# First token group: x loaded first, statistics and transposes in halves, a fused argmax, keys before route

### Which function is being tuned?

```python
xn = _layernorm(x)
# attention
qkv = xn @ W_qkv.T + b_qkv                      # q, k, v
scores = einsum('bqd,bkd->bqk', q, k) / sqrt(128) * M   # M: 0.99 ** (i - j) for i >= j, else 0
att = scores @ v
# experts: every token takes only the one that its router picks
idx = argmax(xn @ router_w.T + router_b)
y_e = relu(relu(xn @ w1_e + b1_e) @ w2_e + b2_e)        # 32 experts, hidden width 32
out = x + att + y_idx
```

### Which lines change?

For group 0 the load of x comes first and the attention weights follow it on the same queue; bias and row weights are issued from ScalarE behind its first activation. Statistics, scale and normalization are done for two halves of the group, and the halves are transposed into two banks. The first half is copied out by ScalarE, the second by VectorE. The argmax of every group takes the logits from PSUM with the bias added and the maximum kept in one operation for each tile of 128 tokens, then compares and weighs in one more for each. The first three hidden blocks are begun product by product instead of block by block, the key products of group 0 go to another bank ahead of the route, the gate is built in two parts, two weight splits move from VectorE to GpSimd and two small bias subtractions from GpSimd to VectorE, and 12 instead of 8 matmuls of ones open the kernel. Waits that are only counted anew are left out below.

```diff
...
-WARM = 8
+WARM = 12
...
+def first(h):
...
+    return slice(h * GT // 2, (h + 1) * GT // 2)
...
+xk_first = [ps_xk[:, 0:GT // 2], ps_y[:, 0:GT // 2]]
...
 @block.sync
 def _(sp):
...
+    sp.dma_start(wattn[:], wattn_d).then_inc(wattn_in, 16)
...
+    def norm_scale_first(h):
+        tiles = slice(h * HT, (h + 1) * HT)
+        wait(pool, eps_ready, h + 1)
+        pool.tensor_tensor(rstd[:, tiles], var_eps[:, tiles], minus_half[:, tiles],
+                           ALU.pow).then_inc(rstd_ready, 1)
...
-    pool.wait_ge(parts_ready, 1)
-    pool.tensor_tensor(bias_rest[:], bias[:], bias_parts[:], ALU.subtract).then_inc(rest_ready, 1)
-    norm_scale(0)
-    pool.wait_ge(parts_ready, 2)
-    pool.tensor_tensor(bias_rest2[0:E, :], bias_rest[0:E, :], bias_parts[0:E, :],
-                       ALU.subtract).then_inc(rest2_ready, 1)
+    norm_scale_first(0)
+    norm_scale_first(1)
+    pool.wait_ge(w1_hi_ready, 1)
+    pool.tensor_tensor(w1_lo[:, 0:W1_FIRST], w1[:, 0:W1_FIRST], w1_hi[:, 0:W1_FIRST].bitcast(F32),
+                       ALU.subtract).then_inc(w1_lo_ready, 1)
...
+    pool.wait_ge(w2_hi_ready, 1)
+    pool.tensor_tensor(w2_lo[:, 0:W2_FIRST], w2[:, 0:W2_FIRST], w2_hi[:, 0:W2_FIRST].bitcast(F32),
+                       ALU.subtract).then_inc(w2_first_ready, 1)
...
 @block.scalar
 def _(act):
-    act.dma_start(wattn[:], wattn_d).then_inc(wattn_in, 16)
-    act.dma_start(bias[:], b_d).then_inc(bias_in, 16)
-    act.dma_start(row_w[:, 0:D + E], wvr_d).then_inc(wvr_in, 16)
...
+    act.dma_start(bias[:], b_d).then_inc(bias_in, 16)
+    act.dma_start(row_w[:, 0:D + E], wvr_d).then_inc(wvr_in, 16)
...
+    act.wait_ge(rest_ready, 1)
+    act.activation(bias_parts[0:2 * E, :], bias_rest[0:2 * E, :], ACT.Copy).then_inc(parts_ready, 1)
...
-    act.wait_ge(rest_ready, 1)
-    act.activation(bias_parts[0:2 * E, :], bias_rest[0:2 * E, :], ACT.Copy).then_inc(parts_ready, 1)
...
+    act.wait_ge(xT_mm, 1)
+    act.activation(xT[:, 0:HT, :], xk_first[0], ACT.Copy).then_inc(xT_ready, 1)
...
+    act.activation(xT_hi[:, first(0)], xk_first[0], ACT.Copy).then_inc(xT_hi_ready, 1)
+    act.wait_ge(xT_late_ready, 1)
+    act.activation(xT_hi[:, first(1)], xk_first[1], ACT.Copy).then_inc(xT_hi_ready, 1)
+    act.activation(w1_hi[:, W1_FIRST:], w1[:, W1_FIRST:], ACT.Copy).then_inc(w1_hi_ready, 1)
...
-    evacuate_x(0)
-    act.activation(w1_hi[:, W1_FIRST:], w1[:, W1_FIRST:], ACT.Copy).then_inc(w1_hi_ready, 1)
...
+    act.activation(w2_hi[:, W2_FIRST:], w2[:, W2_FIRST:], ACT.Copy).then_inc(w2_hi_ready, 1)
...
-    act.activation(w2_hi[:, W2_FIRST:], w2[:, W2_FIRST:], ACT.Copy).then_inc(w2_hi_ready, 1)
...
+    hidden_hi(0, 1)
+    hidden_hi(0, 2)
...
-        if g == 0:
-            hidden_hi(g, 1)
-            hidden_hi(g, 2)
...
-    def norm_apply(n):
...
-        wait(dve, xT_mm, n)
-        for t in range(NT):
+    def norm_stats_first(h):
...
+        tiles = range(h * HT, (h + 1) * HT)
+        for t in tiles:
+            part = dve.bn_stats(stats[:, t, :], x[:, t * P:(t + 1) * P])
+        part.then_inc(stats_step, 1)
+        wait(dve, stats_step, 2 * h + 1)
+        for t in tiles:
+            part = dve.bn_aggr(mv[:, t, :], stats[:, t, :])
+        part.then_inc(stats_step, 1)
+        wait(dve, stats_step, 2 * h + 2)
+        dve.tensor_scalar(var_eps[:, tiles.start:tiles.stop], mv[:, tiles.start:tiles.stop, 1], EPS, None,
+                          ALU.add).then_inc(eps_ready, 1)
...
+    def norm_apply(n, tiles=range(NT)):
+        wait(dve, rstd_ready, n + 2 if tiles.start == 0 and n > 0 else tiles.stop // HT)
+        wait(dve, xT_mm, n + 1 if n > 0 else 0)
+        for t in tiles:
...
-        wait(dve, xT_hi_ready, n + 1)
+        wait(dve, xT_hi_ready, n + 2)
...
-    def evacuate_route_rows(n):
+    def evacuate_leanings(n):
...
-            dve.tensor_tensor(route_rows[:, 2 * k:2 * k + 2, :],
-                              bank[:].rearrange("p (t c) -> p t c", t=2)[:, :, D:VW],
-                              row_b[:, D:VW].unsqueeze(1).broadcast_to([P, 2, E + 1]),
-                              ALU.add).then_inc(route_rows_ready, 1)
+            dve.tensor_tensor(lean[:, 2 * k:2 * k + 2],
+                              bank[:].rearrange("p (t c) -> p t c", t=2)[:, :, D + E],
+                              row_b[:, D + E:].broadcast_to([P, 2]), ALU.add).then_inc(lean_ready, 1)
...
+    def build_gate(b0, b1):
...
+        rows = slice(b0 * EB, b1 * EB)
+        shape = [QE, (b1 - b0) * EB, H]
+        dve.tensor_tensor(gate[:, rows, :], bias_parts[:, D:].unsqueeze(1).broadcast_to(shape),
+                          const[0:QE, C_GATE + b0 * EB:C_GATE + b1 * EB].unsqueeze(2).broadcast_to(shape),
+                          ALU.min).then_inc(gate_ready, 1)
...
     def rank_top(n):
-        logits = route_rows[:, :, 0:E]
-        wait(dve, route_rows_ready, 2 * n + 2)
-        dve.tensor_reduce(top[:], logits, AX.X, ALU.max).then_inc(argmax_step, 1)
...
-        dve.tensor_tensor(is_top[:], logits, top[:].unsqueeze(2).broadcast_to([P, NT, E]),
-                          ALU.is_equal).then_inc(argmax_step, 1)
...
-        dve.tensor_tensor(rank[:], is_top[:],
-                          const[:, C_DESC:C_GATE].unsqueeze(1).broadcast_to([P, NT, E]),
-                          ALU.mult).then_inc(argmax_step, 1)
...
+        wait(dve, rows_mm, n + 1)
+        for t in range(NT):
+            bank = (ps_a, ps_b)[t // 2]
+            c = (t % 2) * SEQ + D
+            part = dve.tensor_tensor_reduce(logits[:, t, :], bank[:, c:c + E], row_b[:, D:D + E], 1.0,
+                                            LOWEST, ALU.add, ALU.max, top[:, t:t + 1])
+        part.then_inc(argmax_step, 1)
...
+        for t in range(NT):
+            part = dve.scalar_tensor_tensor(rank[:, t, :], logits[:, t, :], top[:, t:t + 1],
+                                            const[:, C_DESC:C_GATE], ALU.is_equal, ALU.mult)
+        part.then_inc(argmax_step, 1)
...
-    norm_stats(0)
+    norm_stats_first(0)
+    norm_stats_first(1)
...
+    dve.wait_ge(parts_ready, 1)
+    dve.tensor_tensor(bias_rest[:], bias[:], bias_parts[:], ALU.subtract).then_inc(rest_ready, 1)
+    norm_apply(0, range(0, HT))
...
-    norm_apply(0)
+    norm_apply(0, range(HT, NT))
+    dve.wait_ge(xT_mm, 2)
+    dve.tensor_copy(xT[:, HT:, :], xk_first[1]).then_inc(xT_late_ready, 1)
+    dve.wait_ge(parts_ready, 2)
+    dve.tensor_tensor(bias_rest2[0:E, :], bias_rest[0:E, :], bias_parts[0:E, :],
+                      ALU.subtract).then_inc(rest2_ready, 1)
...
-    dve.wait_ge(w1_hi_ready, 1)
-    dve.tensor_tensor(w1_lo[:, 0:W1_FIRST], w1[:, 0:W1_FIRST], w1_hi[:, 0:W1_FIRST].bitcast(F32),
-                      ALU.subtract).then_inc(w1_first_ready, 1)
-    split_x(0)
+    for h in range(2):
+        dve.wait_ge(xT_hi_ready, h + 1)
+        dve.tensor_tensor(xT_lo[:, first(h)], xk_first[h], xT_hi[:, first(h)].bitcast(F32),
+                          ALU.subtract).then_inc(xT_lo_ready, 1)
...
+    rank_top(0)
+    dve.wait_ge(parts_ready, 3)
+    build_gate(0, LEAD)
+    build_gate(LEAD, NB)
...
-    evacuate_route_rows(0)
-    rank_top(0)
...
-    dve.wait_ge(parts_ready, 3)
-    dve.tensor_tensor(gate[:], bias_parts[:, D:].unsqueeze(1).broadcast_to([QE, E, H]),
-                      const[0:QE, C_GATE:C_MASK].unsqueeze(2).broadcast_to([QE, E, H]),
-                      ALU.min).then_inc(gate_ready, 1)
+    evacuate_leanings(0)
...
-    dve.wait_ge(w2_hi_ready, 1)
-    dve.tensor_tensor(w2_lo[:, 0:W2_FIRST], w2[:, 0:W2_FIRST], w2_hi[:, 0:W2_FIRST].bitcast(F32),
-                      ALU.subtract).then_inc(w2_first_ready, 1)
...
+    def lead_hidden():
...
+        lead = [(ps_hid[b][:], slice(b * P, (b + 1) * P)) for b in range(LEAD)]
+        wait(pe, w1_hi_ready, 1)
+        wait(pe, xT_hi_ready, 2)
+        for acc, w in lead:
+            pe.matmul(acc, w1_hi[:, w], cols(xT_hi, 0), start=True, stop=False)
+        wait(pe, xT_lo_ready, 2)
+        for acc, w in lead:
+            pe.matmul(acc, w1_hi[:, w], cols(xT_lo, 0), start=False, stop=False)
+        wait(pe, w1_lo_ready, 1)
+        for acc, w in lead:
+            pe.matmul(acc, w1_lo[:, w], cols(xT_hi, 0), start=False, stop=False)
...
+        if g == 0 and b == 0:
+            wait(pe, w2_first_ready, 1)
+        if g == 0 and b == NB // 2:
+            wait(pe, w2_lo_ready, 1)
...
+    def transpose_first(h):
+        for t in range(HT):
+            wait(pe, xn_ready, h * HT + t + 1)
+            part = pe.transpose(xk_first[h][:, t * P:(t + 1) * P], xn[:, h * HT + t, :], ident)
+        part.then_inc(xT_mm, 1)
...
     def row_products(n):
...
+            if n == 0 and t == HT:
+                wait(pe, xT_late_ready, 1)
...
     def key_products(n):
-        wait(pe, route_ready, n + 1)
-        pe.matmul(ps_xk[:], g_hi[:], cols(xT_hi, n), start=True, stop=False)
-        pe.matmul(ps_xk[:], g_hi[:], cols(xT_lo, n), start=False, stop=False)
```

(109 more changed lines are left out.)

### Where does the old version spend its time?

How to read it: one execution, slowest core, us unless ns; L and a number is a source line. 1 busy time by engine, 2 the same in 40 slices (tenths; PEclk the granted TensorE clock), 3 DMA queues, 4 the chain that set the end, 5 groups by cost and what they waited for, 6 DMA issues and landing times.

```text
span 93.2 us, 1296 instructions
## 1 busy us (share of the span) xinstructions
PE 84.6 (91%) x437; PEld 65.3 (70%) x437; DVE 57.9 (62%) x155; ACT 37.0 (40%) x73; POOL 20.4 (22%) x27
## 2 busy tenths in 40 slices
PE   5958899669799999999999999999999998999960
PEld 5936696336678796766787967667878676878950
DVE  0065539794969995719689957187897174283530
ACT  0515630984074207452642074526520745243100
POOL 4017060485005001260050002610500023005000
PEclk9999999999999999999999999999999999999998
DMA  1999950000000000020000000200000002000003
GB/s 22 199 305 414 441 222 0 0 0 0 4 0 7 0 0 0 0 113 0 0 4 7 0 0 0 113 0 0 0 0 7 0 0 113 0 0 0 0 0 113
DMA packets 2181, 4.85 MB, mean 52 GB/s; under 512 B 256, under 2 KB 1136, under 8 KB 2048
## 3 DMA queue, kind: packets, MB, share of 16 engines
q1 hardware_dynamic: 1728, 4.42, 12.8%
q10 hardware_dynamic: 400, 0.28, 1.1%
q0 software_dynamic: 48, 0.08, 0.6%
HBM read 3.73 MB, written 1.05 MB: 51 GB/s over the span
## 4 chain that ended last, share of the span: by engine, by line
PE 76%; DVE 10%; DMA 5%; issue 2%; ACT 2%; POOL 1%; DVEq 1%
PE ps_hid L552 7%; PE ps_hid L544 7%; PE ps_hid L546 6%; PE ps_hid L545 6%; PE ps_y L564 6%; PE ps_y L566 5%; PE ps_y L563 5%; DMA x<-in_x 5%; PE ps_xk L598 5%; PE ps_a L606 3%; PE ps_b L606 3%; DVE hid_lo L375 2%; PE ps_b L639 2%; PE ps_att L652 2%; DVE stats L380 2%
## 5 line engine op out<-in xcount | busy, mean ns | idle before, releaser
L375 DVE SCALAR_TENSOR_TENSOR hid_lo<-ps_hid,hid_hi 128x512 fp32r<-128x512 f32 x32 | 21.7, 689 | 12.6 <-ACT hid_hi L295 12.3
L295 ACT ACTIVATE hid_hi<-ps_hid 128x512 fp32r<-128x512 f32 x32 | 19.0, 598 | 22.1 <-PE ps_hid L552 22.1
L544 PE MATMUL ps_hid<-xT_hi,w_hi 128*128 128x512 f32 x32 | 13.7, 430 | 0.9 <-DVE w_lo L496 0.9
L563 PE MATMUL ps_y<-hid_hi,w_hi 128*128 128x512 f32 x24 | 12.8, 535 | 0.0
L545 PE MATMUL ps_hid<-xT_lo,w_hi 128*128 128x512 f32 x32 | 12.7, 398 | 0.0
L546 PE MATMUL ps_hid<-xT_hi,w_lo 128*128 128x512 f32 x32 | 12.6, 394 | 0.0
L552 PE MATMUL ps_hid<-route,gate 96*128 96x512 bf16 x32 | 11.6, 389 | 0.8 <-DVE gate L490 0.8
L260 POOL TENSOR_TENSOR sc_lo<-sc,sc_hi 128x512 fp32r<-128x512 f32 x4 | 5.1, 1276 | 20.8 <-ACT sc_hi L323 20.8
L564 PE MATMUL ps_y<-hid_hi,w_lo 128*128 128x512 f32 x24 | 9.5, 395 | 0.0
L566 PE MATMUL ps_y<-hid_lo,w_hi 128*128 128x512 f32 x24 | 9.5, 394 | 0.0
L394 DVE TENSOR_SCALAR xn<-x,mv,rstd 128x128 f32<-128x128 f32 x16 | 4.8, 360 | 6.7 <-POOL rstd L243 6.7
(11 more groups left out here) (119 smaller groups left out, 162.8 us busy)
## 6 DMA issues: line engine op xcount, KB each, us to landing
w<-in_w SPq DMA_DIRECT2D x2, 512.0 KB, 7.4
x_byT<-in_xT SPq DMA_DIRECT2D x1, 1024.0 KB, 10.8
x<-in_x SPq DMA_DIRECT2D x1, 768.0 KB, 9.1
outT_d<-outT SPq DMA_DIRECT2D x3, 256.0 KB, 2.5
x<-in_x SPq DMA_DIRECT2D x1, 256.0 KB, 4.8
outT_d<-outT SPq DMA_DIRECT2D x2, 128.0 KB, 2.1
wattn<-in_wattn ACTq DMA_DIRECT2D x1, 129.0 KB, 4.9
const<-in_const SPq DMA_DIRECT2D x1, 128.0 KB, 7.7
```

The lines of the kernel that those rows point to most:

```text
L295: act.activation(hid_hi[:, b, :], ps_hid[k % RP][:], ACT.Relu).then_inc(hid_hi_ready, 1)
L375: dve.scalar_tensor_tensor(hid_lo[:, b, :], ps_hid[k % RP][:], 0.0, hid_hi[:, b, :].bitcast(F32), ALU.max, ALU.subtract).then_inc(hid_lo_r ...
L544: pe.matmul(acc, w1_hi[:, w], cols(xT_hi, g), start=True, stop=False)
L563: pe.matmul(ps_y[:], w2_hi[:, w], hid_hi[:, b, :], start=False, stop=False)
```

### What were the times without the change?

| | |
|---|---|
| time, median of 3 runs | 95.29 us (94.72 to 95.41) |
| the profiled execution | 94.97 us, its span 93.2 us |
| TensorE (PE) busy | 84.6 us, 91% |
| VectorE (DVE) busy | 57.9 us, 62% |
| ScalarE (ACT) busy | 37.0 us, 40% |
| GpSimd (POOL) busy | 20.4 us, 22% |
| granted TensorE clock, mean | 0.996 |
| chain that ended last | TensorE 76%, VectorE 10%, DMA 5% |
| x of group 0 lands | 5.50 us |
| group 0 row products | 11.03 to 13.53 us |
| transposes of group 1 | begin at 23.90 us |

### Faster or slower?

Run time went up by 0.82%.

The kernel after takes 96.08 us (median of 20 runs, 95.03 to 97.19), the one before 94.94 us in the same runs. Over the undisturbed runs, which the ratio alone uses, it is 1.0082 times the time before (95% interval 1.0055 to 1.011): slower by 0.8%, where 93.1 us was forecast. The profiled execution took 95.95 us with a span of 93.3 us, against 94.97 and 93.2 us before.

The account below looks back on a forecast made before the run. The prediction took a chain of single steps on group 0, not TensorE's work, as the bound. Terms 1.7 + 0.3 + 0.6 = 2.6 us, less 0.4, left 2.2 us: 93.1 us, range 92.2 to 94.5 us.

Parts of the forecast that it names:

- weight split of 0.60 us: Between the hidden splits on VectorE: moving it to GpSimd, taken to be idle enough, saves 0.6 us.
- keys ahead of route fill TensorE's wait: TensorE, group 0: key products placed before the route occupy its wait; no separate saving was given.
- the quick pace: Group 0's row products: more warm-up matmuls without a pause bring them from 2.5 us to near 1.1 us.
- the halves of the split of x: VectorE, group 0: these two, not the row products, set the argmax's start; one costs 0.69 us whole.
- where 11.8 was forecast: Start of group 0's argmax: at about 11.8 us instead of 13.5, a gain of 1.7 us.
- The rule that time won ahead of group 1's scores is won at the end: From group 1's transposes at 23.9 us TensorE runs almost alone, so what comes earlier there comes earlier at the end.
- where 1 us was forecast: Group 0's row products: transposing in halves lets them start about 1 us earlier.
- argmax itself: Group 0's argmax, 13.53 to 15.91 us before: four fused passes and four small ones save perhaps 0.3 us.
- 0.4 us off for a later issue of bias and row weights: Deduction of 0.4 us: issues over 1 us later behind the activation table load, and VectorE waits for bias before normalizing.
- its slower case: Bias taking 7.2 us from its later issue: normalizing over 2 us later, time about 95.9 us; slower by over 1%: 0.04.
- Cutting the gate in two: Group 0's gate, 1.14 us: TensorE gets its part sooner, VectorE still does all before the hidden splits; no separate saving.

### Why was the prediction wrong?

**The main cause.** The change made the kernel slower by 0.8% (ratio 1.0082, 1.0055 to 1.011) although group 0's argmax starts 3.4 us earlier. The gain was lost because GpSimd's weight splits, more of them since the change, now run in the very stretch in which VectorE now does the argmax. VectorE's operations that read two SBUF operands queued behind them: four rank operations of 128 x 32 elements took 3.68 us instead of the 0.74 us that they take in group 1. With one wait more, which lets GpSimd begin those three splits only behind the gate, and nothing else changed, they took 0.74 us and the kernel 92.6 us, 0.9702 times the kernel before (0.9649 to 0.9756). With the splits beside the next operations instead, the one-hot comparison went from 0.56 to 1.70 us and the gate from 1.28 to 3.42 us. That GpSimd's splits hold these operations up is shown by these two runs; the way in which they do is read from the rows and from the page named below.

The Trainium skill, "SBUF — State Buffer", section "Who interferes with whom", says that a VectorE instruction with two SBUF inputs contends with a GpSimd instruction that reads SBUF, since its second input comes through a shared read interface, and that one with a single SBUF input outside the two-port modes does not. The traces agree: one rank operation ended 0.04 to 0.05 us after each of the three splits, while the maximum of the ranks (one SBUF input) kept 0.29 us beside a split, and the logits with their bias (one input in PSUM, one in SBUF) 0.19 us. Of VectorE's two-port modes the page says that whoever issues first holds the shared ports for the whole instruction and the other is blocked. Whatever their mode, the rank operations behave that way here, and the splits of 512 columns in their turn grew from 1.28 to 1.57 us beside the gate, so that both sides paid.

**The step that failed.** The prediction sent the weight split of 0.60 us to GpSimd, "which I take to be idle enough". It counted GpSimd's free time and not what its work does to VectorE; it credited 0.60 us to the move, while the rank operations grew by 2.9 us (3.68 against 0.74). In the kernel before GpSimd made only two splits, one up to 13.61 us, just before VectorE's argmax began at 13.66 us, and one behind the gate. Rows of its timeline:

```profile
12.07 1.54 POOL L271 TENSOR_TENSOR w_lo<-w,w_hi 128x640 fp32r<-128x640 f32 x1 [2.95 <-ACT w_hi L341]
...
17.63 1.29 POOL L274 TENSOR_TENSOR w_lo<-w,w_hi 128x512 fp32r<-128x512 f32 x1 [4.02 <-ACT w_hi L345]
```

**The second cost, not foreseen.** The prediction said that "keys ahead of route fill TensorE's wait". The three key products ended at 12.72 us, and no matmul ran from then to 15.40 us. Row products done early and argmax late leave TensorE with 1.10 us of work between 12 and 16 us; its granted clock then fell from 1.00 (2.4 GHz) to 0.50 (1.2 GHz) until 23.3 us, and matmuls of 512 columns went from 0.23 to 0.43 us. With matmuls of ones filling the wait and the argmax as slow as before, the clock stayed at 1.00, the span fell by 1.2 us and the kernel took 94.13 us, 0.9887 times the kernel before. The Trainium skill, "TensorE: Matmul & The Clock Gate", section "What's actually happening", gives the two levels and says that an idle engine is put back to the lower one; both are seen here. The mean clock of a whole execution does not tell this cost: 6 of 13 further runs of the kernel before had a mean of 0.96 too, and spans of 93.3 to 93.8 us against 93.0 to 94.0 us in the others; where in the span it was lower there is not known. The two costs are not independent: with the splits held back TensorE waited less and the clock stayed at 1.00 in this part, so that one wait for GpSimd brought the whole 3.1 us of span.

**What was right.** The row products came down to the quick pace (from 8.60 to 9.93 us: 1.3 us instead of 2.5, with 1.1 forecast) and the halves of the split of x, not they, released the argmax. It started at 10.09 us, where 11.8 was forecast. The rule that time won ahead of group 1's scores is won at the end held as well: the scores begin at 25.04 us in the kernel after, 23.85 with the filling and 21.92 with the splits held back, and the spans are 93.3, 92.1 and 90.2 us. The forecast of 93.1 us is near the 92.6 us of the kernel without the contention, but that is in part luck. Row products began 2.4 us earlier (8.60 instead of 11.03 us), where 1 us was forecast, so the start of the argmax gained 3.4 us instead of 1.7. Against that the argmax itself gained nothing, and with the splits held back it is GpSimd's splits, then its scaling for group 1, that set the start of the scores.

**What was misjudged in the other direction.** The prediction took 0.4 us off for a later issue of bias and row weights, and its slower case rested on that. ScalarE's two issues went out at 0.98 and 1.40 us (1.17 and 1.65 us before), while the activation table load was still running beside them (0.74 to 2.02 us), and no longer behind the attention weights in their queue: bias took 4.0 us instead of 5.0, row weights 4.2 instead of 7.2. The rows of the DMA issues after:

```profile
row_w<-in_wvr ACTq DMA_DIRECT2D x1, 80.0 KB, 4.2
bias<-in_b ACTq DMA_DIRECT2D x1, 60.0 KB, 4.0
```

**The argmax itself** was forecast to be 0.3 us shorter. It is not: with the splits held back it takes 2.27 us from the start of its first operation to the end of the one-hot comparison (10.27 to 12.54 us), against 2.25 us in the kernel before (13.66 to 15.91 us). Cutting the gate in two brought nothing either: the gate matmul starts 1.36 us after the start of the gate in both kernels (15.21 to 16.57 us, and 15.82 to 17.18 us). The first part was ready at 15.76 us, but ScalarE copied out the route until 16.42 us.

**Left open:** the last 0.8%. The contention and the clock explain why the gain of about 3 us went (the profiled spans are 93.3 and 93.2 us). That the time came out above the one before lies mostly in the part outside the profiled span, 1.7 to 2.9 us in the kernel after and 1.8 us in the kernel before. It spreads up to 3.0 us with the splits held back too and is 1.8 us with TensorE's wait filled. But TensorE waits in the kernel before as well, where nothing spreads, so the cause stays open. A part lies in the span: in 7 of the 20 runs of the kernel after the mean granted clock was 0.94 instead of 0.96 and the span 94.1 to 94.7 us instead of 93.1 to 93.7; where the clock was low for longer in them is not known.

### What carries over to other kernels?

Before work is moved to GpSimd "because it is idle", look at what VectorE does in the same stretch: if both read SBUF and VectorE's operation has two SBUF operands, each small operation of VectorE may wait out a whole large one of GpSimd, and a chain cut into many small passes waits many times. Place such GpSimd work beside VectorE operations that read PSUM (the copies of v from PSUM took 0.41 us beside a split and without one), or behind the chain, with an explicit wait. Then look again at what follows on GpSimd itself: with the splits behind the gate, its own chain sets the pace. And when work in front of a wait is made quicker, the wait grows: check whether TensorE stays busy enough in it to keep its clock.

### What did the runs show that was not expected?

- Four VectorE operations of 128 x 32 elements took 3.68 us beside three GpSimd subtractions and 0.74 us alone; GpSimd's subtraction of 512 columns took 1.57 us beside VectorE's gate and 1.28 us alone.
- The granted clock fell to 0.50 behind 4 us with 1.10 us of work, and stayed there for 7 us, of which TensorE was busy in most. In the run with the splits beside the gate it fell at 16.1 us although TensorE's longest pause since 12 us was 1.1 us.
- One VectorE operation with a single SBUF input, the addition of eps on 128 x 4 elements, took 0.53 us beside a GpSimd subtraction and 0.17 us alone, while the maximum of the ranks and the statistics, with a single SBUF input too, kept their times beside one (0.29 and 0.86 us).
- A DMA issue on ScalarE written behind an activation went out at 0.98 us, before that activation (2.03 us) had run.
